# Skip taps through a DRAM table, an early run of products on GpSimd, and a new order of the shared expert's preparation

### What is the reference?

```python
# x, ctx: (8, 128, 256); 16 heads of 8 channels; ker: (16, 256); skip D: (16,)
kv  = einsum('bhil,bhjl->bijhl', ctx, ctx)            # products of channels
y   = causal_conv(kv, ker) + kv * D                   # by FFT in the reference
x  += tanh(g_xattn) * einsum('bijhl,bhil->bjhl', y, layernorm(x))
inp = layernorm(x)
n   = w_norm * inp * rsqrt(mean(inp**2) + 1e-6)
w, sel = top_k(softmax(n @ w_router), 4)
moe = sum over the 4 of  w * (silu(n @ w_gate[e]) * (n @ w_up[e])) @ w_down[e]   # at most 128 rows an expert
sh  = sigmoid(n @ w_shared_gate) * ((silu(n @ sw_gate) * (n @ sw_up)) @ sw_down)
out = x + tanh(g_ffn) * (inp + moe + sh)
```

### Which lines change?

The skip is added once to tap 0 of a 16 x 384 table of taps, which is stored to DRAM; the Toeplitz matrices of heads 4 to 15 are read back out of it with overlapping rows. Heads 0 to 3 still get a scaled diagonal, now reversed. The first products move from VectorE to GpSimd, which forms all of them; it takes other pairs to sum. The low parts are cut by chunk of the shared expert, and four of its six chunks come after the choice. TensorE runs 40 transposes first. VectorE sums the last pair before the choice of the first half (top 4) and its gains.

```diff
-        on_pool = (2, 4, 6, 8, 10, 12, 14)
+        on_pool = (1, 5, 7, 8, 9, 10, 13, 14)
 # SyncE
+            sp.dma_start(taps_sb, taps).then_inc(in_taps, 16)
+            sp.dma_start(taps_skip, skip[0:1].rearrange("o h -> h o")).then_inc(in_taps, 16)
...
+            sp.dma_start(x_sb[:, QB:B], x[:, QB:B]).then_inc(in_x[2], 16)
+            sp.wait_ge(taps_ready, 1)
+            sp.dma_start(t_dram, taps_sb).then_inc(taps_stored, 16)
+            sp.wait_ge(taps_stored, 16)
             for n in range(1, HC):
-                sp.dma_start(toep[:, n * QH:(n + 1) * QH], ker[:, n * QH:(n + 1) * QH]).then_inc(in_toep[n + 1], 16)
-            sp.dma_start(x_sb[:, QB:B], x[:, QB:B]).then_inc(in_x[2], 16)
+                sp.dma_start(toep[:, n * QH:(n + 1) * QH], bass.AP(
+                    tensor=t_dram.tensor, offset=t_dram.offset + n * QH * (P + L) + 1,
+                    ap=[[1, P], [P + L, QH], [1, L]])).then_inc(in_toep[n + 1], 16)
...
-            sp.wait_ge(split_lo, 4)
-            w_load(sp, 0)
-            w_load(sp, 1)
...
             w_load(sp, 4)
             w_load(sp, 5)
             z_store(0)
+            sp.wait_ge(split_lo, 2 * CH - 1)
+            w_load(sp, 0)
+            w_load(sp, 1)
+            z_store(1)
             sp.wait_ge(unit_done, LAST)
             w_load(sp, 6)
-            z_store(1)
 # GpSimd
-            def low_part(i):
+            def low_part(v):
                 pool.wait_ge(split_hi, 1)
-                c, n = divmod(i, 2)
-                f = slice(n * FS, (n + 1) * FS)
-                nc.gpsimd.tensor_tensor(sgu[1][:, c, f], sgu_raw[:, c, f], sgu[0][:, c, f].bitcast(F32),
-                                        ALU.subtract).then_inc(split_lo, 1)
+                m = rows_of(v)
+                starts = (v * P, FS + FS % P + v * P) if m == P else (v * P,)
+                for f0 in starts:
+                    f = slice(f0, f0 + (P if m == P else 2 * m))
+                    nc.gpsimd.tensor_tensor(sgu[1][:, :, f], sgu_raw[:, :, f], sgu[0][:, :, f].bitcast(F32),
+                                            ALU.subtract).then_inc(split_lo, 1)
...
+            pairs(0, 0, (0, 1, 2))
             add_skip(0)
+            pairs(0, 1, (0,))
             add_skip(1)
-            pool.wait_ge(kv0_ready, 3)
-            for hc in range(1, HC):
-                pairs(0, hc, (0, 1, 2))
-                add_skip(hc + 1)
-            pool.wait_ge(skip_added, HC + 1)
-            sum_units(2)
-            sum_units(4)
+            pairs(0, 1, (1, 2))
+            pairs(0, 2, (0, 1, 2))
+            pairs(0, 3, (0, 1, 2))
+            sum_units(1)
+            pool.wait_ge(skip_added, 2)
             pairs(1, 0, (0, 1, 2))
-            sum_units(6)
             pairs(1, 1, (0, 1, 2))
+            sum_units(5)
+            sum_units(7)
+            pairs(1, 2, (0, 1, 2))
             sum_units(8)
-            pairs(1, 2, (0, 1, 2))
+            sum_units(9)
+            pairs(1, 3, (0, 1, 2))
             sum_units(10)
-            pairs(1, 3, (0, 1, 2))
             low_part(0)
             low_part(1)
-            sum_units(12)
-            low_part(2)
-            low_part(3)
+            sum_units(13)
             sum_units(14)
             count_choices(0)
+            for v in range(2, CH):
+                low_part(v)
             scale_rows(0)
 # ScalarE: 4 scaled diagonals for 16; two of them ahead of root(0); three of the first four rows of q (OWN_Q), for two
 # ScalarE: base(0) behind half_tanh, choice_numbers(0) and ranks_out later
 # VectorE
+            dve.wait_ge(in_taps, 32)
+            V.tensor_tensor(taps_sb[:, P:P + 1], taps_sb[:, P:P + 1], taps_skip, ALU.add).then_inc(taps_ready, 1)
             q_scales(0)
             normalise()
-            dve.wait_ge(in_ctx[0], 16)
-            product(V, 0, 0, 0, kv0_ready)
-            product(V, 0, 0, 1, kv0_ready)
-            product(V, 0, 0, 2, kv0_ready)
             transposed_out()
...
-                    if k == 3:
-                        gains(0)
                     if k == 6:
                         stage_lo(0)
-                    if k == 7:
-                        choose(0)
             units_sum(PAIRS - 1)
+            choose(0)
+            gains(0)
             sh_mul(0)
 # TensorE
             pe.wait_ge(consts, 6)
+            for n in range(WARM):      # WARM = 40
+                T.transpose(PREP[3][:, 0:P], ident[:], ident[:])
...
+                if v < CH:
+                    pe.wait_ge(split_lo, min(2 * v + 2, 2 * CH - 1))
                 if v == 0:
                     pe.wait_ge(t_out, 1 + NB)
-                    pe.wait_ge(split_lo, 4)
...
             sh_gu(0)
             sh_gu(1, (0,))
-            ranks(0)
             out_T(2)
             out_T(3)
             sh_gu(1, (1,))
             sh_gu(2)
+            ranks(0)
             sh_dn(0)
```

More of the change, by code:

```diff
@@ L7, with build @@
 ALU, ACT, AX = mybir.AluOpType, mybir.ActivationFunctionType, mybir.AxisListType
-def build(nc, x, ctx, g_xattn, g_ffn, ker, skip, w_norm, w_router, w_gu, w_down, sw_gu,
-          sw_down, w_sgate, w_norm_row, out, z_dram, y_dram):
+def build(nc, x, ctx, g_xattn, g_ffn, ker, taps, skip, w_norm, w_router, w_gu, w_down, sw_gu,
+          sw_down, w_sgate, w_norm_row, out, z_dram, y_dram, t_dram):
     P, B, L = x.shape
-    NHEAD = ker.shape[1]
+    NHEAD = taps.shape[0]
     HD = P // NHEAD
@@ L37, in build @@
     RX, RY = 8, 4
+    WARM = 40
+    OWN_Q = 3
     CH = -(-FS // P)
@@ L55, in build @@
         tanh_g = sb("tanh_g", [P, 2])
-        skip_sb = sb("skip_sb", [P, NHEAD])
+        skip_sb = sb("skip_sb", [P, QH])
         primed = sb("primed", [P, 2])
@@ L72, in build @@
         rv = sb("rv", [P, 2, QB])
-        z_bias, b_scale, b_bias, b_gain = (sb(n, [P, QB]) for n in ("z_bias", "b_scale", "b_bias", "b_gain"))
+        z_bias = sb("z_bias", [P, QB])
+        b_scale, b_bias, b_gain = (sb(n, [P, 2, QB]) for n in ("b_scale", "b_bias", "b_gain"))
         z = sb("z", [P, B, D])
@@ L114, in build @@
         sgu_raw = wgu[:].rearrange("p r n c f -> p (r n c f)")[:, 0:4 * FS].rearrange("p (c f) -> p c f", c=2)
+        taps_home = slot_hot[:].rearrange("p b k s -> p (b k s)").bitcast(F32)[0:NHEAD]
+        taps_sb = taps_home[:, 0:P + L]
+        taps_skip = taps_home[:, P + L:P + L + 1]
         toep_flat = toep[:].rearrange("p h l -> p (h l)")
@@ L120, in build @@
         CHUNK = NE * QH * NC
-        diag = kv_flat[:, 4 * CHUNK:4 * CHUNK + NHEAD * P].rearrange("p (h t) -> p h t", h=NHEAD)
+        diag = kv_flat[:, 4 * CHUNK:4 * CHUNK + QH * P].rearrange("p (h t) -> p h t", h=QH)
+        turned = kv_flat[:, 4 * CHUNK + QH * P:4 * CHUNK + (QH + 1) * P]
         back = kv_flat[:, 0:B * TOPK * D].rearrange("p (t k d) -> p t k d", t=B, k=TOPK)
@@ L143, in build @@
             "in_skip in_gates in_small in_shared in_sdn in_norm z_stored y_zeroed out_done")
+        in_taps, taps_ready, taps_stored, turned_ready = sems("in_taps taps_ready taps_stored turned_ready")
         in_ctx = [sem(f"in_ctx{i}") for i in range(3)]
@@ L155, in build @@
             "dve_step mv_ready sd_ready rq_ready q_ready q_ready_dve t_in t_out t_out_dve diag_ready skip_added")
-        kv_ready, kv0_ready, unit_done, unit_read, oT_ready, oT_shared, halved, oT_out, x1_ready = sems(
-            "kv_ready kv0_ready unit_done unit_read oT_ready oT_shared halved oT_out x1_ready")
+        kv_ready, unit_done, unit_read, oT_ready, oT_shared, halved, oT_out, x1_ready = sems(
+            "kv_ready unit_done unit_read oT_ready oT_shared halved oT_out x1_ready")
         mv2_ready, rv_got, norm_ready, gain_ready, z_ready, base_ready, xnT_out, xnT_ready, logits_done, arg_ready, ex_ready, half_ready = sems(
@@ L214, in _ @@
             w_load(sp, 3)
-            sp.wait_ge(pool_step, 3)
+            sp.wait_ge(pool_step, 4)
             sp.dma_start(y_dram.rearrange("(p r) d -> p r d", p=P),
                          zeros.unsqueeze(1).broadcast_to((P, TOPK * B, D))).then_inc(y_zeroed, 16)
-            sp.wait_ge(split_lo, 4)
-            w_load(sp, 0)
-            w_load(sp, 1)
             def z_store(g):
@@ L271, in _ @@
             nc.gpsimd.memset(ones[:], 1.0).then_inc(consts, 1)
-            pool.wait_ge(pool_step, 2)
+            nc.gpsimd.memset(turned, 0.0).then_inc(pool_step, 1)
+            pool.wait_ge(pool_step, 3)
+            nc.gpsimd.affine_select(out=turned, in_=turned, compare_op=ALU.not_equal, fill=1.0, base=1 - P,
+                                    pattern=[[1, P]], channel_multiplier=1).then_inc(turned_ready, 1)
             nc.gpsimd.affine_select(out=ident[:], in_=ident[:], compare_op=ALU.not_equal, fill=1.0, base=0,
@@ L286, in add_skip @@
                 pool.wait_ge(in_toep[n], 16)
-                heads = slice(2 * n, 2 * n + 2) if n < 2 else slice(QH * (n - 1), QH * n)
+                heads = slice(2 * n, 2 * n + 2)
                 pool.wait_ge(diag_ready, heads.stop)
@@ L292, in pairs @@
```

(63 more changed lines are left out.)

### Where does the old version spend its time?

The page is one execution under the profiler, slowest core; times in us unless marked ns, Lnnn a source line. Parts: engine busy times, 40 slices in busy tenths (PEclk is TensorE's granted clock), DMA queues, the critical chain, the costliest instruction groups (busy, mean ns, idle before and its releaser), DMA issues.

```text
span 206.7 us, 2939 instructions
## 1 busy us (share of the span) xinstructions
PE 180.4 (87%) x888; PEld 138.9 (67%) x888; DVE 117.2 (57%) x298; ACT 81.0 (39%) x193; POOL 126.8 (61%) x140
## 2 busy tenths in 40 slices
PE   0299499978869999999999999999999998999990
PEld 0266276645657887777777777777677776888870
DVE  0858979999997959443353223222233322138895
ACT  2470664009525756014453344343244432811110
POOL 3289999999998242277787777777777335200000
PEclk9999999999999999999999999999999999999997
DMA  4899999800049986033599999999733211199602
GB/s 128 301 405 380 291 305 385 297 9 2 0 152 292 301 290 222 0 101 102 137 295 324 301 309 304 307 315 309 239 105 102 76 39 50 62 330 350 221 0 102
DMA packets 21262, 42.58 MB, mean 206 GB/s; under 512 B 3078, under 2 KB 14283, under 8 KB 21248
## 3 DMA queue, kind: packets, MB, share of 16 engines
q1 hardware_dynamic: 17600, 34.05, 50.0%
q0 software_dynamic: 3072, 8.08, 12.5%
q10 hardware_dynamic: 576, 0.27, 0.6%
HBM read 32.22 MB, written 10.49 MB: 207 GB/s over the span
## 4 chain that ended last, share of the span: by engine, by line
PE 49%; POOL 19%; DVE 13%; DMA 11%; issue 5%; ACT 1%; DVEq 0%; POOLq 0%; ACTq 0%
PE banks L1010 12%; PE banks L1089 10%; DMA y_scratch<-toep,row_to 9%; PE banks L1110 8%; PE banks L1023 8%; POOL kv L262 6%; POOL sgu_lo L302 4%; POOL prod L310 3%; DVE x_sb L873 3%; PE banks L924 2%; POOL toep L346 2%; PE banks L1077 2%; DMA x_sb<-in_x 2%; PE banks L1101 2%; POOL y_scratch L351 2%
## 5 line engine op out<-in xcount | busy, mean ns | idle before, releaser
L351 POOL DMA_INDIRECT y_scratch<-toep,row_to x32 | 33.4, 1043 | 17.1 <-ACT toep L499 9.8
L346 POOL DMA_INDIRECT toep<-z_scratch,row_of x32 | 31.3, 979 | 17.1 <-DVE row_of L715 7.6
L775 DVE TENSOR_TENSOR act_u<-act_g,banks 128x176 f32<-128x176 f32 x32 | 10.8, 337 | 41.7 <-ACT act_g L493 41.7
L924 PE MATMUL banks<-kv,toep 128*128 128x384 f32 x64 | 27.3, 509 | 5.5 <-DVE prod L621 4.0
L1089 PE MATMUL banks<-wgu,xeT 128*128 128x352 f32 x80 | 27.0, 460 | 0.0
L1023 PE MATMUL banks<-sdn,sa 128*128 128x256 f32 (+1 forms) x96 | 23.0, 382 | 0.7 <-DVE sa L760 0.7
L499 ACT ACTIVATE toep<-banks 128x256 f32<-128x256 f32 x32 | 12.3, 383 | 27.7 <-PE banks L1110 13.9
L1110 PE MATMUL banks<-wdn,toep 88*128 88x256 f32 x80 | 20.9, 383 | 1.6 <-DVE toep L781 1.0
L262 POOL TENSOR_TENSOR kv<-ctxT 128x512 f32<-128x512 f32 x21 | 21.3, 1042 | 0.6 <-DVE kv L262 0.6
L781 DVE COPY toep<-banks 88x256 f32<-88x256 f32 x32 | 13.5, 421 | 14.2 <-PE banks L1101 14.2
L1023 PEld LDWEIGHTS banks<-sdn,sa 128*128 128x128 f32 (+1 forms) x96 | 17.8, 189 | 4.1 <-DVE sa L760 1.2
(11 more groups left out here) (130 smaller groups left out, 330.4 us busy)
## 6 DMA issues: line engine op xcount, KB each, us to landing
wgu<-in_w_gate_up SPq DMA_DIRECT2D x10, 704.0 KB
kv<-in_w_gate_up SPq DMA_DIRECT2D x6, 704.0 KB
y_scratch<-xnT SPq DMA_DIRECT2D x1, 4096.0 KB, 24.4
kv<-y_scratch SPq DMA_DIRECT2D x8, 512.0 KB, 7.8
wdn<-in_L_ffn_w_down SPq DMA_DIRECT2D x10, 352.0 KB
kv<-in_L_ffn_w_down SPq DMA_DIRECT2D x6, 352.0 KB
toep<-in_L_xattn_ssm_kernel SPq DMA_DIRECT2D x3, 512.0 KB, 8.2
wgu<-in_sw_gate_up SPq DMA_DIRECT2D x2, 704.0 KB, 9.6
```

What stands on the lines that cost most here:

```text
L346: nc.gpsimd.indirect_dma_start(xe[:, e % RX], None, z_dram, bass.IndirectOffsetOnAxis(ap=row_of[:, e:e + 1], axis=0)).then_inc(in_xe[e % R ...
L351: nc.gpsimd.indirect_dma_start(y_dram, bass.IndirectOffsetOnAxis(ap=row_to[:, e:e + 1], axis=0), ye[:, e % RY], None, bounds_check=TOPK * ...
L775: V.tensor_tensor(act_u[:, e % 2], act_g[:, e % 2], bank[e % 2][:, F:2 * F], ALU.mult).then_inc(a_ready, 1)
L924: T.matmul(o, toep[:, h, 0:P], pairs, start=True, stop=False)
```

### What were the times without the change?

| what | before |
|---|---|
| median of 3 runs (lowest to highest) | 210.73 us (209.79 to 211.87) |
| profiled execution: own time, span | 208.63 us, 206.7 us |
| busy share of the span: TensorE, VectorE, GpSimd, ScalarE | 87%, 57%, 61%, 39% |
| mean granted TensorE clock | 0.994 |
| chain that ended last: TensorE, GpSimd, VectorE, DMA | 49%, 19%, 13%, 11% |

### Faster or slower?

Change in run time: -3.7%.

| what | before | after |
|---|---|---|
| median of 10 runs (lowest to highest) | 210.91 us (209.15 to 211.87) | 202.95 us (202.19 to 203.93) |
| ratio, 95% interval | | 0.9629 (0.9595 to 0.9662) |
| profiled execution: own time, span | 208.63, 206.7 us | 203.58, 201.7 us |
| busy share: TensorE, VectorE, GpSimd, ScalarE | 87%, 57%, 61%, 39% | 92%, 57%, 65%, 39% |
| chain that ended last: TensorE, VectorE, DMA, GpSimd | 49%, 13%, 11%, 19% | 45%, 24%, 12%, 7% |

What follows compares the result with a forecast made beforehand. GpSimd's chain of waits bounds TensorE's shared-expert start, then VectorE; TensorE is nearly full afterwards. Start 6.3 us earlier, less about 1 us, nets 5.3: 210.7 - 5.3 = 205.4 us, range 202.3 to 209.0.

Steps and rivals of the forecast that it cites:

- the side: Whole kernel: faster by over 1%, chance 0.83; within 1%, 0.11; slower by over 1%, 0.06.
- GpSimd's relief: Ahead of the shared expert: fewer skip additions and low parts bring GpSimd there 8.6 us earlier, at about 50 us.
- VectorE then the limit: Ahead of the shared expert: VectorE's rows' low part ends at 52 to 53 us, TensorE starts at about 52.5, gaining 6.3.
- The choice and gains cost back 1 us: Ahead of the first shared product and the second half's residual, choice and gains now stand, costing back about 1 us.
- The 40 transposes end about when q arrives: At TensorE's opening: the 40 transposes should end about when q arrives; no gain was counted for them.
- Experts and tail shift as they are: After the shared expert: experts and tail just move earlier, weights of pairs 0 and 1 landing ahead of use.
- The table's round trip: Early loads: the store queues, later loads held up 6 us or more, 213 us; slower by over 1% had chance 0.06.
- the sum's base: Whole kernel: 210.7 us, the time before the change, from which the net 5.3 us was subtracted.

### Why was the prediction right on the side and short on the size?

The change made the kernel 8.0 us faster (210.91 to 202.95 us); 5.3 were forecast. The main cause is the forecast one: work that GpSimd did ahead of the shared expert's first matmul, and for which TensorE waited 2.6 us, went away (three additions of the skip) or behind it (most of the low parts, the subtractions that make the low half of the shared expert's weights). That matmul starts at 51.60 us for 58.79. Both are shown singly: with the later low parts put back ahead of it the kernel took 210.13 us, and with the three skip additions put back on GpSimd 206.52. The 40 leading transposes, whose worth the forecast put at nothing, are a condition of it: without them the changed kernel took 205.32. The three losses, 7.2, 3.6 and 2.4 us, add up to more than the gain, since any one of them holds the same start back. The moved first products, the other pairs that GpSimd sums and the later choice were not tested alone. What was left out is TensorE's clock.

- **GpSimd's relief, forecast 8.6 us, its low parts done by 50 us.** Near: 49.1, which is 9.5 us earlier. The first products did fall into idle time, from 5.88 us on.
- **VectorE then the limit, TensorE's start at 52.5 us.** Near, but in part by luck: 51.60. VectorE still waited 2.88 us for GpSimd's sum of the eleventh pair, so GpSimd kept the chain up to 46.5 us, and putting its additions back moved the start by nearly their full 3.8 us. The 2.42 us of products taken from VectorE did not by themselves bring its first pair forward: that starts at 12.69 us for 14.56 before, but at 15.53 without the 40 transposes. Nor did the choice of the first half leave VectorE's stretch ahead of the rows' low part: before, it starts at 58.36 us, behind that part (54.93). And the rows' low part was taken at its old 2.18 us and ran in 1.21.
- **The choice and gains cost back 1 us.** More: they run from 54.04 to 56.84 us ahead of VectorE's first shared product; TensorE waited 0.57 us for the third chunk's low parts and 0.88 for the second half's choice (0.33 before). Of 7.19 us at the first shared matmul 5.35 are left at the first expert, so 1.8 went back; how it divides was not tested.
- **The 40 transposes end about when q arrives.** Right: 9.39 us, q at 9.61. But their worth was put at nothing, and without them the changed kernel lost 2.4 us: the first matmuls go at half pace, VectorE starts late, GpSimd waits for it, and the first shared matmul starts at 54.78 us, so that nearly half of the 7.19 us by which it came earlier hang on them. In the kernel before they were worth nothing that could be measured (ratio 1.000, 0.996 to 1.004), as GpSimd ended the wait there either way.
- **Experts and tail shift as they are.** Nearly: 5.35 us ahead at the first expert, 5.0 at the end of the span.
- **The table's round trip as the danger.** It did not come: the loads behind it started 3.8 us after the store, and TensorE waited 0.18 us.

The step that failed for the size is the sum's base. The 5.3 us were read from one execution at 208.63 us, and subtracted from a median of 210.7: the term missing is the clock after the wait for GpSimd. A second trace of the kernel before, with the same wait of 2.63 us, showed 0.50 from 60 us on, and 5.95 us for the first 18 shared matmuls where the first trace had 4.36: 1.6 us that no row of the first trace held. That most executions lose this is inferred from their mean granted clock (0.989 or less in 16 of 22 timed runs, median 210.0 us, for 208.4 in the other six). With the wait filled by 20 transposes whose result nothing reads the kernel before took 208.97 us for 210.38, ratio 0.995 (0.9906 to 0.9995). In the changed kernel the wait is 1.3 us and the granted clock stays at 1.00 behind it, as it does in the traces without the 40 transposes (1.0 us) and with the additions put back (1.3). So about 5.0 to 5.4 us of the gain are the earlier start and some 1.0 to 1.6 the clock. The traces hold 6.7 us of the 8.0, from the second one of the kernel before (210.25 us) to that of the changed kernel (203.58); the other 1.3 are the distances of these two executions from their medians (0.66 and 0.63 us), and their cause stays open.

The Trainium skill, "TensorE: Matmul & The Clock Gate", Part 1, says that the default state is throttled and that activity releases the throttle, and that the point of the release varies from run to run. The traces show such a variation for the fall: one kernel with one wait of 2.63 us kept 1.00 in one trace and fell to 0.50 in the other. That page's two rates, 1.2 and 2.4 GHz, are the 0.50 and 1.00 of the granted clock.

### What carries over to other kernels?

Where one engine's side work ends the wait ahead of a full stretch of TensorE, split that work by what the first matmuls need and send the rest behind: putting it back ahead cost 7.2 us for 4.9 us of GpSimd's time, as the start came 6.4 us later and the clock fell to 0.50 behind the longer wait. A wait of TensorE can cost more than itself: look at the granted clock behind it (here 1.6 us behind a wait of 2.6, in one trace of two), and where the timed runs are all slower than the profiled one, take a second trace before summing. A faster start can be worth something only once the engine that hid it has been relieved: the 40 transposes gave nothing measurable in the kernel before and 2.4 us in the changed one.

### What did the runs show of the hardware that was not expected?

- The granted clock does not tell of the opening. Without the leading transposes the windows from 8 to 16 us have 1.00, yet eight transposes took 1.94 us for 1.09, and the first two 128x384 matmuls 1.49 for 0.81.
- VectorE and GpSimd held one another up. The subtraction of the rows' low part, the same instruction, took 2.18 us in the kernel before, where it started inside GpSimd's own subtractions, and 1.21 in the changed one, where it started 0.16 us ahead of GpSimd's addition; that addition then took 1.53 us where it usually takes 0.61. GpSimd lost time before, too: its two subtractions beside VectorE's took 4.26 us, the two ahead of them 3.28, and they were the last link ahead of the first shared matmul. The Trainium skill, "SBUF — State Buffer", "SBUF: two separate sides", says that a VectorE operation with both inputs in SBUF and a GpSimd operation that reads SBUF take turns at a shared port pair, the one that starts first holding it for its whole instruction. The numbers fit that: 1.53 less 0.61 is 0.92 us, nearly the 1.05 that VectorE's instruction still had to run when GpSimd's began.
